# Second stage: where VectorE's extra work and two ScalarE copies stand within the sixteen steps

## What was changed

VectorE's `between` is split in three: `ahead_of_maximum` (step 5's normalisation, step 9's gate sum, step 13's gated product), `after_nms`, between the bias and `rope` (both `shifted_low` parts in step 2, the statistics in step 4, the gate sums of steps 8 and 10, the gated products of 12 and 14), and `ahead_of_sums`, between `unit_copy` and the inversion of the sums (`split_high` in step 3, `split_low` in step 6 in place of 11, the residual in step 15, and `split_table`, in step 11 in place of 7). ScalarE's two `shifted_high` copies go from the end of step 0 to steps 1 and 2, ahead of the exps; `layernorm_rstd` of step 4 goes behind the exps; step 11's copy of the values goes from ScalarE to VectorE, ahead of the sums.

```diff
@@ -978,10 +978,12 @@
             @block.scalar
             def _(act):
-                def shifted_high(base):
+                def shifted_high(base, part):
                     act.wait_ge(S["fx"], base + 32)
-                    nc.scalar.copy(xs0[0][64:P, WINDOW + 1:WINDOW + SEQ], YB[64:P, 0:SEQ - 1]).then_inc(S["fxa"], 8)
-                    nc.scalar.copy(xs0[0][0:64, WINDOW:WINDOW + SEQ], YB[0:64, :]).then_inc(S["fxa"], 8)
+                    if part == 0:
+                        nc.scalar.copy(xs0[0][64:P, WINDOW + 1:WINDOW + SEQ], YB[64:P, 0:SEQ - 1]).then_inc(S["fxa"], 8)
+                    else:
+                        nc.scalar.copy(xs0[0][0:64, WINDOW:WINDOW + SEQ], YB[0:64, :]).then_inc(S["fxa"], 8)
                 def copy_xs(base, parts):
                     act.wait_ge(S["xlo"], base + 32)
@@ -1023,9 +1025,8 @@
                             square(n, c)
                         if k % 2 == 0 and not tail and not (last and k > 12):
                             rsqrt(n - 1, (k + 3) // 4, (0 if k % 4 == 2 else 1))
-                        if k == 4 and not first:
-
-                            layernorm_rstd(nc, mv, eps, log_var, rstd, ln_f[1], ln_f[2], ln_f[3], base - 16, 16)
+                        if k in (1, 2) and not tail and not last:
+                            shifted_high(base, k - 1)
                         elif k == 6 and not first:
                             act.wait_ge(S["xnt"], base)
                             act.wait_ge(S["fw"], 16 * (layer_of(it - 1) + 1))
@@ -1051,17 +1052,17 @@
                                                      scale=inv[:, t % 2, 2 * (c // 2), head:head + 1],
                                                      accum_out=sums_b[:, k % 2, unit:unit + 1]
                                                      ).then_inc(S["exp"], 1)
+                        if k == 4 and not first:
+                            layernorm_rstd(nc, mv, eps, log_var, rstd, ln_f[1], ln_f[2], ln_f[3], base - 16, 16)
                         if k == 6 and not first:
                             act.wait_ge(S["xnT"], base)
                             nc.scalar.copy(xn_p[0][:, :], xnT[:, :]).then_inc(S["xnh"], 16)
-                        if front and c % 2:
+                        if front and c % 2 and not (k == 11 and not last):
                             value_copy(it, t + 1, c // 2)
                         if not (first and k == 0) and not (tail and k > 0) and k not in DVE_COPIES:
                             act.wait_ge(S["pt"], base + k)
                             at_least(act, S["av"], base + k - 2)
                             nc.scalar.copy(prT[:, (k + 1) % 2, :], PB[0:KEYS, :]).then_inc(S["pte"], 1)
-                        if k == 0 and not tail and not last:
-                            shifted_high(base)
                         if k == 10 and not first:
                             nc.scalar.preload_act_table_set(GELU)
                         if tail and k in FINAL:
@@ -1073,7 +1074,8 @@
                 nc.scalar.preload_act_table_set(EXP_LN)
                 act.wait_ge(S["ones"], 7)
-                shifted_high(-16)
+                shifted_high(-16, 0)
+                shifted_high(-16, 1)
                 copy_xs(-16, (0, 1))
                 for c in range(4):
                     square(c, c)
@@ -1155,46 +1157,75 @@
                         dst = qT[:, t % 2, 4 * half:4 * half + 4, :]
                     dve.tensor_copy(dst, src).then_inc(S["tev"], 1)
-                def between(it, k, base, first, ends):
-
...
+                def value_copy(it, t, half):
+                    dve.wait_ge(S["vm"], 8 * it + 2 * t + half + 1)
+                    at_least(dve, S[f"vd{half}"], 48 * (4 * it + t))
+                    dve.tensor_copy(vt[:, t % 2, half, :], VALUE[half][:, :]).then_inc(S["vev"], 1)
+
+                def normalise(base):
+                    dve.wait_ge(ln_f[3], base)
+                    for j in range(TILES):
+                        dve.tensor_scalar(xs[:, j, :], YB[:, j * DIM:(j + 1) * DIM], mv[:, j, 0:1], rstd[:, j:j + 1],
+                                          ALU.subtract, ALU.mult).then_inc(S["xn"], 4)
+
+                def gate_sum(base, i):
+                    m = HCH[i][1]
+                    dve.wait_ge(S["gate"], base - 16 + (4, 8, 16)[i])
+                    dve.tensor_scalar(gel[0:m, i, :], YB[0:m, :], fw[0:m, FW_B1 + 3 + i:FW_B1 + 4 + i], None,
+                                      ALU.add).then_inc(S["ge"], (4, 4, 8)[i])
+
+                def gated(base, i):
+                    m = HCH[i][1]
+                    dve.wait_ge(S["aa"], base - 16 + (4, 8, 16)[i])
+                    dve.wait_ge(S["act"], base)
+                    dve.scalar_tensor_tensor(out=gel[0:m, i, :], in0=YB[0:m, :],
+                                             scalar=fw[0:m, FW_B1 + i:FW_B1 + i + 1], in1=gel[0:m, i, :],
+                                             op0=ALU.add, op1=ALU.mult).then_inc(S["u"], (4, 4, 8)[i])
+
+                def residual(it, base):
+                    dve.wait_ge(S["w2"], base)
+                    xb = X[:, bass.ds(TILES * ((it - 1) % BATCH), TILES), :]
+                    dve.tensor_tensor(xb, YB[:, :].rearrange("p (t c) -> p t c", t=TILES), xb,
+                                      ALU.add).then_inc(S["xw"], 16)
+
+                def ahead_of_maximum(k, base, first):
+                    if first:
+                        return
+                    if k == 5:
+                        normalise(base)
+                    elif k == 9:
+                        gate_sum(base, 1)
+                    elif k == 13:
+                        gated(base, 1)
+
+                def after_nms(it, k, base, first, ends):
+
+                    if k == 2 and not ends:
+                        shifted_low(base, 0)
+                        shifted_low(base, 1)
                     if first:
                         return
                     if k == 4:
                         dve.wait_ge(S["sh"], base)
                         layernorm_stats(dve, lambda j: YB[:, j * DIM:(j + 1) * DIM], stats, mv, ln_f[0], ln_f[1],
                                         base - 16, 16)
-                    elif k == 5:
-                        dve.wait_ge(ln_f[3], base)
...
+                    elif k in (8, 10):
+                        gate_sum(base, k - 8)
+                    elif k in (12, 14):
+                        gated(base, k - 12)
+
+                def ahead_of_sums(it, k, base, first, ends):
+
+                    if k == 3 and not ends:
+                        split_high(it)
+                    elif k == 6 and not ends:
+                        split_low(it)
+                    elif k == 15 and not first:
+                        residual(it, base)
+                    elif k == 11:
+                        if not ends:
+                            value_copy(it, 3, 1)
+                            split_table(it)
                 def body(it, first=False, last=False, tail=False):
                     base = STEPS * it
@@ -1204,7 +1235,7 @@
                         front = not tail and not (last and t == 3)
                         if not tail and not (last and k > 12):
                             norms(n - 1, (k + 3) % 4)
-                        between(it, k, base, first, tail or last)
+                        ahead_of_maximum(k, base, first)
                         if not tail:
                             dve.wait_ge(S["sim"], base + k + 1)
                             at_least(dve, S["exp"], 4 * (base + k - 1))
@@ -1218,10 +1249,12 @@
                             dve.tensor_tensor(nms[:, k % 2, :].rearrange("p (h j) -> p h j", h=2),
                                               SH[:, :, 2 * KEYS:2 * KEYS + 2], q_inv,
                                               ALU.mult).then_inc(S["nms"], 1)
+                        after_nms(it, k, base, first, tail or last)
                         if front:
                             rope(n, (t + 1) % TILES, c, layer_of(it + 1) if t == 3 else layer_of(it))
                         if not tail and not (last and k > 13):
                             unit_copy(n - 2, ((k + 2) // 4) % TILES, (k + 2) % 4)
+                        ahead_of_sums(it, k, base, first, tail or last)
                         if not tail:
                             dve.wait_ge(S["exp"], 4 * (base + k + 1))
                             dve.reciprocal(rs[:, k % 2, :], sums_b[:, k % 2, :]).then_inc(S["rec"], 1)
```

## What the kernel has to compute

```python
for i in range(DEPTH):                                   # 6 layers, 8 sequences of 512 tokens, 128 channels
    x = attn_layer(shift_tokens(x), Wqkv[i], q_scale[i], k_scale[i], Wo[i]) + x
    x = ffn_layer(shift_tokens(x), ln_g[i], ln_b[i], W1[i], b1[i], W2[i], b2[i]) + x
...
# attn_layer: 16 heads of 64, l2-normalised and rotated q and k, a window of 32 keys back
sim = jnp.where(mask, -jnp.finfo(sim.dtype).max, jnp.einsum('bhwie,bhwje->bhwij', bq, bk2) * QK_SCALE)
out = jnp.einsum('bhwij,bhwje->bhwie', jax.nn.softmax(sim, -1), bv2)
...
# ffn_layer
xn = (x - mu) / jnp.sqrt(var + 1e-05) * g + bln
a, gate = jnp.split(xn @ W1 + b1, 2, -1)
return a * jax.nn.gelu(gate, approximate=False) @ W2 + b2
```

## Baseline

| | us |
|---|---|
| median of 3 runs (lowest to highest) | 5059.53 (5058.79 to 5059.67) |
| profiled execution, its own time | 5058.74 |
| its span | 5056.6 |
| TensorE matmuls busy | 4692.2 (93%) |
| VectorE busy | 4356.0 (86%) |
| ScalarE busy | 3488.5 (69%) |
| GpSimd busy | 2668.9 (53%) |

### Its profile

One profiled execution on the slowest core, in us unless ns is written; L12 is line 12 of the kernel. 1 busy time (PEld: TensorE's weight loads), 2 busy tenths in 40 slices (PEclk: granted clock), 3 DMA queues, 4 the chain that ended last, 5 costly groups with the idle time before them and its releaser, 6 DMA issues. The chain is left out here.

```text
span 5056.6 us, 131643 instructions
## 1 busy us (share of the span) xinstructions
PE 4692.2 (93%) x46304; PEld 3447.9 (68%) x46304; DVE 4356.0 (86%) x9905; ACT 3488.5 (69%) x11058; POOL 2668.9 (53%) x2522
## 2 busy tenths in 40 slices
PE   7999999998999999999999999999999999999997
PEld 4666666665777777777777776777777777776775
DVE  7888888887888888888888888888888888888887
ACT  3444444445777777777777777777777777777775
POOL 5555555554555555555555555555555555555552
PEclk9999999998999999999999999999999999999998
DMA  1000000001111111111111111111112111111111
GB/s 47 3 3 3 3 1 3 3 3 48 44 46 42 45 46 51 44 44 46 43 52 46 44 43 46 51 45 44 46 41 55 46 41 46 44 49 44 44 43 55
DMA packets 106089, 188.91 MB, mean 37 GB/s; under 512 B 20064, under 2 KB 26976, under 8 KB 105056
## 3 DMA queue, kind: packets, MB, share of 16 engines
q1 hardware_dynamic: 105440, 180.50, 13.5%
HBM read 25.23 MB, written 4.19 MB: 6 GB/s over the span
## 5 line engine op out<-in xcount | busy, mean ns | idle before, releaser
L1048 ACT ACTIVATE pr<-SB,nms,inv 128x96 f32<-128x96 f32 x3072 | 1280.0, 426 | 431.1 <-DVE nms L1218 430.2
L741 POOL TENSOR_TENSOR pr<-pr,rs 128x384 f32<-128x384 f32 x768 | 634.9, 827 | 1562.1 <-DVE rs L1227 1562.1
L725 POOL TENSOR_TENSOR rot<-rot,t 128x512 f32<-128x512 f32 x768 | 1001.7, 1304 | 5.2 <-DVE t L1139 5.2
L790 PE MATMUL Q<-whi,xs_hi 128*128 128x512 f32 x1152 | 555.4, 482 | 160.5 <-DVE kT L1156 157.3
L1014 ACT ACTIVATE sq<-Q 128x512 f32<-128x512 f32 x768 | 460.2, 599 | 333.1 <-PE Q L792 305.4
L1048 ACT ACTIVATION_READ_ACCUMULATOR pr<-SB,nms,inv 128x1 f32 x3072 | 612.0, 199 | 0.0
L1137 DVE TENSOR_TENSOR rot<-Q,tab 128x512 f32<-128x512 f32 x768 | 531.3, 692 | 25.9 <-ACT sq L1014 23.5
L834 PE MATMUL OB<-prT,v 96*64 96x64 f32 x12288 | 527.2, 228 | 0.6 <-ACT prT L1062 0.6
L352 PE MATMUL OB<-probsT,vg 128*128 128x512 f32 x1024 | 526.5, 597 | 0.0
L1211 DVE TENSOR_REDUCE SB<-SB 128x4 f32<-128x384 f32 x768 | 429.3, 559 | 109.5 <-PE SB L820 103.0
L1139 DVE TENSOR_TENSOR t<-Q,tab 128x512 f32<-128x512 f32 x768 | 522.9, 681 | 0.0
(11 more groups left out here) (147 smaller groups left out, 10451.0 us busy)
## 6 DMA issues: line engine op xcount, KB each, us to landing
v<-vt SPq DMA_DIRECT2D x384, 192.0 KB, 2.6
v<-vt SPq DMA_DIRECT2D x384, 128.0 KB, 2.4
v<-vt SPq DMA_DIRECT2D x288, 64.0 KB, 1.9
stage<-in_next SPq DMA_DIRECT2D x47, 224.0 KB, 2.9
v<-vz SPq DMA_DIRECT2D x96, 64.0 KB, 1.9
fw<-in_fw SPq DMA_DIRECT2D x6, 537.0 KB, 4.5
wo<-in_wo SPq DMA_DIRECT2D x6, 512.0 KB, 4.8
x_scratch<-x1s SPq DMA_DIRECT2D x8, 256.0 KB, 2.0
```

The source lines that it names most:

```text
L725: pool.tensor_tensor(rot[:, c, :], rot[:, c, :], t2[:, c % 2, :], ALU.add).then_inc(S["rot0"], 1)
L741: pool.tensor_tensor(pr[:, k % 2, :, :], pr[:, k % 2, :, :], rs[:, k % 2, :].unsqueeze(2).to_broadcast([P, 4, KEYS]), ALU.mult).then_inc(S ...
L790: pe.matmul(dst, hi, whi[:, cols], start=True, stop=False)
L1048: nc.scalar.activation(pr[:, k % 2, unit, :], SH[:, h, j * KEYS:(j + 1) * KEYS], ACT.Exp, bias=nms[:, k % 2, unit:unit + 1], scale=inv[:, ...
```

## Forecast, written ahead of the run

VectorE and TensorE holding each other in the second stage were taken as the bound; 0.65 + 0.5 - 0.4 - 0.2 - 0.2 = +0.35 us, times 47 iterations about +16 us: 5075 us, range 5020 to 5110.

## Timing with the edit

Slower: a run takes 1.1% more time than it did.

| | before | after |
|---|---|---|
| median of 4 runs each, us (lowest to highest) | 5059.6 (5058.79 to 5059.75) | 5113.94 (5113.13 to 5114.04) |
| ratio, 95% interval | | 1.0108 (1.0095 to 1.012) |
| profiled execution's span, us | 5056.6 | 5112.3 |
| mean granted TensorE clock | 0.991 | 0.981 |

A forecast was written before the change was run, and what follows sets the result against it.

The forecast's parts named there:

- What holds the even steps: Second stage: VectorE and TensorE hold each other; extras of about 0.69 us ahead of an even step's maximum cost nothing.
- Step 4's statistics: VectorE, moved behind the bias in step 4: 0.88 + 0.38 us, 0.69 of it free, costing about 0.5 us more.
- a free place of 0.69: VectorE's 0.69 us left before the maximum in step 6, taken as free for extras ahead of even steps' maximum.
- Step 8's gate sum: VectorE, 0.74 us, moved from ahead of step 8's maximum to behind the bias: costs about 0.65 us per iteration.
- The gains: Time back per iteration: 0.4 us in step 1, about 0.2 in step 7, about 0.2 in steps 2 and 3.
- Steps 0 and 1: Shifted copies leave step 0, so rope in step 1 no longer waits for the square: 0.4 us back.
- steps 5 to 7: Step 7 without the table on VectorE: about 0.2 us back per iteration.
- steps 2 and 3: Both shifted_low now precede rope, but split_high goes to a free place: about 0.2 us back per iteration.
- Steps 10 to 15: Steps 10, 12, 14 lose nothing; step 15's residual and step 11's value copy move from waits into waits.
- The other side: VectorE's exp waits, 138.2 us, filled and exps earlier; half back beyond the sum gives near 5000 us; faster: chance 0.27.

## Afterwards

### Why the prediction was wrong

Slower was forecast, by about 16 us to 5075 with a range to 5110; 5113.94 us were measured, 54 us slower.

The main cause is the move of the normalisation statistics of step 4 on VectorE, from ahead of the maximum of the scores to behind the exps' bias. With them alone put back ahead of the maximum, the changed kernel took 5031.65 us, 82 us less than 5113.94; with that move alone made in the kernel before (and the rstd behind the exps, which it needs), the time was 5112.71 us, 54 us more than 5058.83.

- **What holds the even steps: right.** The prediction said that the scores of an even step come late, so that VectorE work of the size of the wait costs nothing ahead of the maximum, and that the same work behind the bias delays rope and the copy that TensorE's next projection waits for. In the changed kernel VectorE waits 1.14 us in step 4 and, at full clock, 0.68 us in step 8 for scores, and runs the moved work afterwards. With the gate sums and gated products of steps 8, 10, 12 and 14 put ahead of the maximum as well, the time went from 5031.65 to 5010.36 us.
- **Step 4's statistics, forecast +0.5 us per iteration: this step failed, by size.** They cost 1.11 us in the changed kernel: from step 3's maximum to step 5's it took 10.99 us, and 9.88 with the statistics put back. Two things were wrong with the term. It was what is left of 1.26 us after a free place of 0.69, but by the prediction's own rule a move out of a free place costs the free part; the rest had been paid before the change too. And the free place was taken from step 6, where step 4's is larger: TensorE has the FFN's shift products ahead of its projection there, and with the statistics gone from the place the maximum waits 0.97 us in the kernel before, 1.14 in the changed one. The gap had to be read in the step itself, where the statistics hid it: in the kernel before, VectorE ends the squares' reduction at 3035.44, and the scores end at 3036.35, 0.91 us later.

```profile
3034.77 0.67 DVE L1145 TENSOR_REDUCE ss<-sq 128x8 f32<-128x512 f32 x1
3035.79 0.56 PE L820 MATMUL SB<-kT,qT 64*64 64x96 f32 x16
```

- **TensorE's clock: a term that the sum did not have, and this step failed too.** Step 5's copy comes later, so TensorE idles 1.77 us ahead of the next projection where it idled 1.14, and in 31 of 46 iterations the granted clock then falls to half for about 3 us: 0.91 us in each, 0.62 in the mean. With eight redundant transposes put into that wait, the clock stayed at 1.00 and the time fell to 5084.18 us: 30 us of the loss are the clock's.
- **Step 8's gate sum, forecast +0.65: measured +0.54**, of which steps 10 to 12 gave back 0.09.
- **The gains, forecast 0.8: measured 1.01,** in the changed kernel with all the FFN's extras of the even steps put back ahead of the maximum. Steps 0 and 1 gave 0.34 (forecast 0.4) and steps 5 to 7 gave 0.21 (0.2); steps 2 to 4 gave 0.45 where 0.2 was forecast for steps 2 and 3. Of that, 0.21 stand in step 4, which the sum did not have; they fit the rstd behind the exps, as VectorE's wait of 0.27 us for step 4's exps is gone. Steps 10 to 15 lost nothing, as forecast.
- **The other side, the waits for the exps filled:** it did happen, 138.2 us fell to 53.2, without the time falling. But how long VectorE waits for the scores does not give the loss either. That rose from 96.9 to 379.8 us, of which some 110 us stand in step 15 and cost nothing, and the kernel of 5010.36 us, 48 us faster than before, still has 230.5.

With the measured terms the sum is 0.54 - 0.09 + 1.11 + 0.62 - 1.01 = 1.17 us per iteration, 55 us in 47. That "slower" came out is in part luck: with 0.5 for the statistics and nothing for the clock, as forecast, the other measured terms leave 0.54 - 0.09 + 0.5 - 1.01 = -0.06 us, no loss. The two terms that were too small made the loss.

### What to carry to other kernels

Where two engines hold each other in turn, a wait of one is a free place for work of its size, and it is hidden wherever work already fills it: a move out of such a place costs the part that was free, read in that very step, as what stands ahead of the other engine's work there decides its length. Then ask what the delay opens further on: an idle stretch of TensorE can cost more than its length, since the clock may fall behind it. Of a bundle of moves, put back one at a time: here one move cost 82 us and another kind 21 us, and they hid 48 us of gains in the rest.

### What the runs showed of the hardware

The granted clock fell to 0.50 after an idle stretch of 1.77 us between dense work, but not in every iteration: in 31 of 46 with the same wait ahead. What decides which iterations fall was not settled. With 0.9 or 1.14 us of idle time in that place no iteration had such a fall. The Trainium skill, "TensorE: Matmul & The Clock Gate", section "Part 1: The HAM clock gate", says that a monitor of how busy the array has been sets the share of clock pulses that reach it, half when idle and all when busy; the trace shows these two levels, 0.50 from 3152.5 to 3155 us, after the idle stretch, and 1.00 before and from 3156 us on.

TensorE's busy time rose by 52 us with the same matmuls, while the kernel got slower. The Trainium skill, "Perfetto Trace Analysis", section "Identifying the Most-Contended Engine", warns that matmul busy share is not a measure of how near the engine is to its limit; this case agrees, as both kernels show 93%.
